# One row of 1024 keys per head, and one transfer per part for the later pairs' keys

## The chip, the cores and the metric

The kernel runs on the 8 cores of one Trainium2 chip. Every core runs the same program on data of its own: cores 0 to 3 work on the first of two sequences, cores 4 to 7 on the second. The metric is device time in microseconds (us) of the slowest core. Three runs of the kernel before gave 219.17, 219.9 and 220.52 us, median 219.9 us.

## The reference

The input x has 2 sequences of 1024 tokens with 128 features. The reference is four residual blocks after each other; the change touches the first alone, differential attention:

```
h = layernorm(x)
q = heads(h @ Wq.T) * scaling        # 16 maps (8 heads x 2), 8 features each
k = heads(h @ Wk.T)
v = heads(h @ Wv.T)                  # 8 heads, 16 features each
attn = softmax(q @ k^T + causal mask)            # 1024 x 1024 per map
w = attn[map 0] - lambda * attn[map 1]           # per head
x = x + normalise(w @ v) * gain @ Wo.T
```

Behind it come a mixture of experts (8 experts, the best one is taken and weighed by its gate), a causal linear attention with an exponential feature map and its feed-forward layer, and the same mixture of experts again.

## The kernel before, in words

Tokens lie in 8 tiles of 128; a **half** is 4 tiles (512 tokens, `W5`). Heads are taken two at a time: a **pair** (`PAIR` = 2 heads, `NPAIR` = 4 pairs). Pair 0 is "first", pairs 1 to 3 are "later".

*Operands.* Projected queries and keys of a half are cut into three bf16 parts whose sum is the fp32 value (`PARTS` = 3). VectorE and ScalarE take turns at this: clamp (L1312, VectorE), first part (L725, ScalarE), remainder (L1316, VectorE), second part (L725), third part (L1320, VectorE). The semaphore `s_cut[n][qk]` counts these five steps for half n, keys (qk = 1) or queries (qk = 0); parts 0, 1 and 2 exist at counts 2, 4 and 5. The parts lie in `QP`, one partition per feature of a head. The matrix products want them otherwise: six terms of every feature on neighbouring partitions (`TERMS` = 6, `PITCH` = 8). DMAs from SBUF to SBUF do this re-placing: `load_operands` (L414) issues one DMA per term, so 3, 2 and 1 for the three key parts, 6 in all for one half and one group of heads. A transfer for pair 0 has 32 KB, one for the later pairs 96 KB. `Kop` holds the keys as `[P, NG, HEADS, W5]`: the half is the outer index, the head the inner one, so a head's two halves of keys lie apart.

*Who issues them.* The keys are issued on SP's queue (L495 to L500) in this order: half 0 pair 0, half 0 later pairs, half 1 pair 0, half 1 later pairs, 24 transfers. Behind them on SP come `place_maxima(0)` (L487) and the later ones. The queries of half 0 are issued by POOL (L564 to L568, 6 of 32 KB and 6 of 96 KB), those of half 1 by ScalarE (L745 to L749, the same numbers). Each transfer adds 16 to a semaphore: `s_ldk[n][later]` for keys, `s_ldq[n][later]` for queries.

*Attention.* There are twelve steps (`STEPS`): tiles 0 to 3 for the four pairs (steps 0 to 3), then tiles 4 and 5, then 6 and 7. TensorE, VectorE, ScalarE and POOL all follow one order written out by hand (`ISSUE`, L23); its letters are:

- A: `score_group`, scores of one query tile (L943, with the mask of the diagonal, L950); VectorE takes their maximum over the keys (`maximum`, L1338).
- T: the maxima of a step are split in three by POOL (L593 to L599), transposed (L999), copied by VectorE (L1349) and sent by SP into spare rows of `Qop` (`place_maxima`, L487), so that the next product subtracts them.
- B: `score_item`, the scores once more with the keys on the partitions (L970); ScalarE takes the exponential (L763).
- P: `outputs`, the exponentials times the values (L991). H and others: the end of a head.

The order begins "AAAAAAAATAAAABABATB". Step 0 has six score groups, numbers 0 to 5 here, so groups 6 and 7 already belong to step 1 (pair 1). TensorE runs all of this in order. `score_group` waits at the first group of each step for `s_ldk[half][pair > 0]` and `s_ldq[half][pair > 0]` (L934, L935). Between groups the ring of two score buffers holds TensorE back until VectorE has read one (`s_ring`). Groups before the first B are padded with one product whose result nobody reads (`keep_busy`, L1016).

Two memsets on POOL (L530) fill `Kop` ahead of the loads, one for each half.

Of the kernel before, what the change touches and what calls it, by code (L numbers as in the profile page):

```python
# [43 lines left out]
P = 128  # L44
# [6 lines left out]
GT = 4  # L51
# [153 lines left out]
def hybrid_kernel(nc, x_d, pick_d, wqT_d, wkT_d, wvT_d, woT_d, lam_d, bwq_d, bwk_d, bwv_d, bwo_d, omT_d,  # L205
                  w1_d, b1_d, w2_d, b2_d, gam_d, bet_d, rw_d, rb_d, ew_d, eb_d, out_d):
    ctx = ExitStack()
    with ctx:
# [8 lines left out]
        arena = sb("arena", [P, 15360])  # L217
        E = sb("E", [P, ESLOTS, 2 * PAIR, W5])
        Qop = sb("Qop", [P, NG, HEADS, W5], bf16)
        Kop = sb("Kop", [P, NG, HEADS, W5], bf16)  # L220
        Vu = sb("Vu", [P, HEADS, TB, 32])
        NP = sb("NP", [P, len(STEPS), 2, 2, PAIR, GT])
        NM = sb("NM", [P, len(STEPS), 2, PAIR, GT])
# [190 lines left out]
        def load_operands(queue, n, qk, part, later, done):  # L414

            heads = slice(PAIR, HEADS) if later else slice(0, PAIR)
            rows = slice(FIRST_ROWS, P) if later else slice(0, FIRST_ROWS)
            for t in range(TERMS)[PART_TERMS[qk][part]]:
                queue.dma_start((Qop, Kop)[qk][t:P:PITCH, n, heads, :],
                                QP[rows, qk, part, n * W5:(n + 1) * W5]).then_inc(done, 16)  # L420

        def place(k, n):

# [32 lines left out]
        def _(sp):  # L456
# [37 lines left out]

            for n in range(NG):  # L495
                sp.wait_ge(s_clear[n], 2)
                for later in range(2):
                    for part in range(PARTS):
                        sp.wait_ge(s_cut[n][1], (2, 4, 5)[part])
                        load_operands(sp, n, 1, part, later, s_ldk[n][later])  # L500
            for s in range(len(STEPS)):
                place_maxima(s)
                if s == 3:
# [11 lines left out]
        def _(pool):  # L515
# [11 lines left out]
            pool.memset(half_c[:, :], -0.5).then_inc(s_cst, 1)  # L527
            pool.memset(zero_c[:, :], 0.0).then_inc(s_zero, 1)
            for n in range(NG):
                pool.memset(Kop[:, n, :, :].bitcast(fp32), TWO_ONES).then_inc(s_clear[n], 1)  # L530

            def rsqrt(out, var, tmp, eps, done):

# [356 lines left out]
        def _(pe):  # L890
# [35 lines left out]
            def score_group(n):  # L926
# [4 lines left out]
                if n == 0:  # L931
                    pe.wait_ge(s_oz, CLEARED)
                if n == 0 or GROUPS[n - 1][0] != s:
                    pe.wait_ge(s_ldk[half][pair > 0], 16 * TERMS)  # L934
                    pe.wait_ge(s_ldq[half][pair > 0], 16 * TERMS)  # L935
                first = buffer("A", n)
                if n < EARLY_GROUPS:
# [2 lines left out]
                for j, x in enumerate(heads):  # L940
                    for h in range(2):
                        r = slice(HALF * h, HALF * (h + 1))
                        last = pe.matmul(ps[:, first + h, j * width:(j + 1) * width],  # L943
                                         Qop[r, i // GT, PAIR * pair + x, i % GT * P:(i % GT + 1) * P],
                                         Kop[r, k0 // W5, PAIR * pair + x, 0:width], start=True, stop=not diag)
                    for k in range(2 * diag):
                        for h in range(2):
                            r = slice(HALF * h, HALF * (h + 1))
                            at = (j + 1) * width - P + HALF * k
                            last = pe.matmul(ps[:, first + h, at:at + HALF], tri_rows[r, k, :], tri_keys[r, k, :],  # L950
                                             start=False, stop=k == 1)
                last.then_inc(s_a, 1)

            def score_item(m):
# [12 lines left out]
                for j, x in enumerate(heads):  # L967
                    for h in range(2):
                        r = slice(HALF * h, HALF * (h + 1))
                        last = pe.matmul(ps[:, B_BANKS[(2 * m + h) % len(B_BANKS)], j * width:(j + 1) * width],  # L970
                                         Kop[r, kt // GT, PAIR * pair + x, kt % GT * P:(kt % GT + 1) * P],
                                         Qop[r, half_of(s), PAIR * pair + x, c1 - width:c1], start=True, stop=True)
                        if x == heads[-1]:
                            last.then_inc(s_b, 1)
# [38 lines left out]
            def keep_busy(bank, n):  # L1013

                for _ in range(n):
                    pe.matmul(ps[:, bank, :], identb[:, :], Kop[:, 0, 0, :], start=True, stop=True)  # L1016

            def transpose_heads(g, k, bank):
                pe.wait_ge(s_hn, k + 1)
# [681 lines left out]
```

## Time and profile before

| | |
|---|---|
| median of 3 runs | 219.9 us (219.17 to 220.52) |
| the profiled execution, its own time | 220.29 us |
| its span, first to last instruction, slowest core (core 6) | 218.3 us |
| spans of all cores | 212.8 to 218.3 us |
| TensorE products busy | 184.9 us (85%) |
| VectorE busy | 162.7 us (75%) |
| ScalarE busy | 129.5 us (59%) |
| POOL busy | 95.0 us (44%) |
| DMA, all queues, mean | 27 GB/s |

The profile shows one execution on its slowest core, core 6 here, and rows of the other cores are named as such. Starts are us from the first instruction of that core. A time in square brackets behind a row is how long the engine was idle before it, and what released it. "SPq", "POOLq" and "ACTq" are DMA issues on these queues: the duration of such a row is that of issuing, not of the transfer.

### The profile page before, as it was taken

What the parts mean: (1) busy time and instruction counts of PE and PEld (TensorE: products, weight loads), DVE (VectorE), ACT (ScalarE), POOL (GpSimd) and SP (SyncE); (2) the same over time, 40 slices, a digit from 0 to 9 for tenths busy, and PEclk for the clock granted to TensorE, in tenths of its full rate; (3) what the DMA queues carried; (4) which work ended last, traced back from release to release, by engine and by line L of the source; (5) the groups of instructions that cost most, each with busy time, mean ns of one, the idle gap of its engine ahead of it and who ended that gap; (6) DMA issues with size and microseconds to landing.
All of it is one profiled execution on the core that took longest, in us unless ns stands there. A gap on an engine that the chain in (4) does not pass through costs nothing.

```text
span 218.3 us, 4836 instructions; the slowest of 8 cores (212.8 to 218.3 us)
## 1 busy us (share of the span) xinstructions
PE 184.9 (85%) x1763; PEld 100.8 (46%) x1767; DVE 162.7 (75%) x371; ACT 129.5 (59%) x321; POOL 95.0 (44%) x234
## 2 busy tenths in 40 slices
PE   7576969799899899799999999799999599777980
PEld 7434324335434345344444453553455288663640
DVE  3859777899998997989898964747998752343265
ACT  5047200866875788787979879638886625511323
POOL 7649543844486844643464516171253121001100
PEclk9969555999999999999999999999999967999998
DMA  4005891000221300000000000000000000000000
GB/s 131 18 12 150 201 203 33 6 0 5 56 94 34 80 0 5 1 5 5 1 3 1 4 6 0 3 0 2 0 0 3 2 0 0 0 3 0 0 0 24
DMA packets 8414, 5.95 MB, mean 27 GB/s; under 512 B 2560, under 2 KB 7816, under 8 KB 8392
## 3 DMA queue, kind: packets, MB, share of 16 engines
q1 hardware_dynamic: 6232, 3.74, 6.9%
q10 hardware_dynamic: 1488, 1.05, 2.1%
q0 software_dynamic: 672, 0.86, 1.7%
q8 instruction: 14, 0.23, 0.4%
q14 instruction: 8, 0.07, 0.1%
HBM read 2.27 MB, written 0.13 MB: 11 GB/s over the span
## 4 chain that ended last, share of the span: by engine, by line
PE 45%; DVE 31%; ACT 8%; POOL 6%; issue 5%; DMA 3%; POOLq 0%; ACTq 0%; DVEq 0%
DVE NP L1338 12%; PE ps L991 8%; DVE NM L1338 6%; PE ps L943 6%; PE ps L970 5%; PE ps L1070 4%; PE ps L1140 3%; ACT arena L841 2%; ACT E L763 2%; DMA X<-x 2%; DVE arena L1285 2%; PE ps L1016 2%; DVE st L1277 2%; PE ps L1009 2%; ACT E L816 2%
## 5 line engine op out<-in xcount | busy, mean ns | idle before, releaser
L763 ACT ACTIVATE E<-ps 128x512 f32<-128x512 f32 (+2 forms) x160 | 80.0, 555 | 36.3 <-PE ps L970 34.6
L1338 DVE TENSOR_REDUCE NP<-ps 128x2 f32<-128x1024 f32 (+3 forms) x56 | 61.3, 1142 | 0.9 <-PE ps L950 0.5
L991 PE MATMUL ps<-E,Vu 128*32 128x256 f32 (+3 forms) x576 | 42.3, 388 | 0.0
L943 PE MATMUL ps<-Kop,Qop 64*128 64x512 bf16 (+3 forms) x192 | 32.4, 354 | 7.7 <-DVE NP L1338 3.1
L970 PE MATMUL ps<-Qop,Kop 64*128 64x256 bf16 (+3 forms) x288 | 29.9, 276 | 2.4 <-ACT E L763 1.9
L607 POOL TENSOR_SCALAR_AFFINE_SELECT E<-E 128x512 f32<-128x512 f32 x32 | 20.2, 635 | 19.6 <-ACT E L763 19.5
L1338 DVE TENSOR_REDUCE NM<-ps 128x2 f32<-128x1024 f32 (+3 forms) x24 | 24.1, 1044 | 4.5 <-PE ps L950 4.3
L841 ACT ACTIVATE arena<-ps,WG 128x128 f32<-128x128 f32 x64 | 17.7, 379 | 6.0 <-PE ps L1070 5.3
L943 PEld LDWEIGHTS ps<-Kop,Qop 64*128 64x128 bf16 x192 | 9.8, 96 | 21.9 <-issue 9.2
L1070 PE MATMUL ps<-ew,arena 128*128 128x512 f32 x40 | 19.9, 608 | 0.0
L991 PEld LDWEIGHTS ps<-E,Vu 128*32 128x32 f32 x576 | 13.2, 108 | 12.8 <-issue 6.1
L970 PEld LDWEIGHTS ps<-Qop,Kop 64*128 64x128 bf16 x288 | 10.1, 94 | 19.2 <-ACT E L763 13.1
L534 POOL TENSOR_SCALAR ve<-mv 128x2 f32<-128x2 f32 (+2 forms) x10 | 3.0, 298 | 35.9 <-DVE mv L1280 35.8
L650 POOL TENSOR_TENSOR arena<-arena,half_c 128x4 f32<-128x4 f32 (+1 forms) x12 | 14.7, 1226 | 2.1 <-DVE arena L1383 1.2
L950 PEld LDWEIGHTS ps<-tri_keys,tri_rows 64*128 64x128 bf16 x256 | 12.7, 105 | 4.9 <-issue 2.3
L950 PE MATMUL ps<-tri_keys,tri_rows 64*128 64x64 bf16 x256 | 14.6, 205 | 0.0
L1016 PE MATMUL ps<-Kop,identb 128*128 128x512 bf16 x27 | 10.3, 464 | 1.1 <-DVE NM L1338 0.8
L688 POOL TENSOR_SCALAR E<-E 128x256 f32<-128x256 f32 x7 | 3.2, 456 | 17.4 <-ACT E L816 17.1
L1009 PE MATMUL ps<-pick,arena 128*128 128x68 f32 x64 | 9.5, 281 | 0.6 <-DVE MT L1349 0.2
L1009 PEld LDWEIGHTS ps<-pick,arena 128*128 128x128 f32 x64 | 8.1, 191 | 3.5 <-DVE NP L1338 1.5
L535 POOL TENSOR_TENSOR rstd<-ve,half_c 128x2 f32<-128x2 f32 (+2 forms) x10 | 8.8, 879 | 0.8
L1070 PEld LDWEIGHTS ps<-ew,arena 128*128 128x128 f32 x40 | 6.7, 190 | 5.2 <-issue 5.0
(178 smaller groups left out, 281.1 us busy)
## 6 DMA issues: line engine op xcount, KB each, us to landing
Kop<-arena SPq DMA_DIRECT2D x12, 96.0 KB, 3.6
Qop<-arena POOLq DMA_DIRECT2D x6, 96.0 KB, 3.4
Qop<-arena ACTq DMA_DIRECT2D x6, 96.0 KB, 3.8
ew<-f_ew SPq DMA_DIRECT2D x1, 512.0 KB, 3.9
w<-b_w SPq DMA_DIRECT2D x2, 256.0 KB, 3.1
Kop<-arena SPq DMA_DIRECT2D x12, 32.0 KB, 2.6
X<-x SPq DMA_DIRECT2D x1, 256.0 KB, 4.8
X<-x ACTq DMA_DIRECT2D x1, 256.0 KB, 5.2
```

Of the source, the lines that this page charges most:

```text
L607: pool.affine_select(out=diag, in_=diag, compare_op=ALU.is_ge, fill=0.0, base=0, pattern=[[0, 2 * PAIR], [1, P]], channel_multiplier=-1).t ...
L650: pool.tensor_tensor(MI[:, k, 0:PAIR * tiles_in(k)], MV[:, k, 0:PAIR * tiles_in(k)], half_c[:, 0:PAIR * tiles_in(k)], ALU.pow).then_inc(s_ ...
L763: act.activation(dst, src.rearrange("p (x q) -> p x q", x=len(heads)), ACT.Exp, scale=SCORE_SCALE).then_inc(s_exp, 1)
L841: last = act.activation(EO[:, n % RING, e, :], ps[:, 2 * (n % RING) + b, e % EH * D:(e % EH + 1) * D], ACT.Copy, scale=WG[:, g, j, e:e + 1])
L943: last = pe.matmul(ps[:, first + h, j * width:(j + 1) * width], Qop[r, i // GT, PAIR * pair + x, i % GT * P:(i % GT + 1) * P], Kop[r, k0 / ...
L950: last = pe.matmul(ps[:, first + h, at:at + HALF], tri_rows[r, k, :], tri_keys[r, k, :], start=False, stop=k == 1)
L970: last = pe.matmul(ps[:, B_BANKS[(2 * m + h) % len(B_BANKS)], j * width:(j + 1) * width], Kop[r, kt // GT, PAIR * pair + x, kt % GT * P:(k ...
L991: last = pe.matmul(ps[col:col + 32, PV_BANK, c1 - width:c1], Vu[:, PAIR * STEPS[s][0] + x, kt, :], E[:, row % ESLOTS, 2 * x + h, c1 - widt ...
L1009: last = pe.matmul(ps[:, bank, q * 2 * PAIR * (VD + 1):(q + 1) * 2 * PAIR * (VD + 1)], OT[:, k % 2, c0 + q * P:c0 + (q + 1) * P], pick[:, ...
L1016: pe.matmul(ps[:, bank, :], identb[:, :], Kop[:, 0, 0, :], start=True, stop=True)
L1070: pe.matmul(ps[:, first + b, :], FXT[:, t * P:(t + 1) * P], ew[:, b * EH:(b + 1) * EH, :].rearrange("p e d -> p (e d)"), start=False, stop ...
L1338: dve.tensor_reduce(to[:, :, heads[0]:heads[-1] + 1, i - t0], ps[:, first:first + 2, 0:len(heads) * (k1 - k0)].rearrange("p h (x w) -> p h ...
```

## The change

`Kop` becomes `[P, HEADS, S]`: a head's 1024 keys lie in one row. The keys of pair 0 are transferred as before, 6 DMAs of 32 KB for each half. Those of pairs 1 to 3 are no longer transferred for each half: one DMA per term takes all 1024 columns, 6 DMAs of 192 KB, issued on SP's queue behind the keys of pair 0 of half 1 (`for part in range(PARTS * n)`: none at n = 0, all three parts at n = 1). All of them count on `s_ldk[0][1]`, and every step of a later pair waits for that one. SP issues 18 key transfers in place of 24. The memsets write the same elements in a strided form, and the matrix products read the same elements in the new places. The queries and everything else stay.

```
-        Kop = sb("Kop", [P, NG, HEADS, W5], bf16)
+        Kop = sb("Kop", [P, HEADS, S], bf16)
...
             for t in range(TERMS)[PART_TERMS[qk][part]]:
-                queue.dma_start((Qop, Kop)[qk][t:P:PITCH, n, heads, :],
-                                QP[rows, qk, part, n * W5:(n + 1) * W5]).then_inc(done, 16)
+                if qk == 0:
+                    queue.dma_start(Qop[t:P:PITCH, n, heads, :],
+                                    QP[rows, 0, part, n * W5:(n + 1) * W5]).then_inc(done, 16)
+                else:
+                    cols = slice(0, S) if later else slice(n * W5, (n + 1) * W5)
+                    queue.dma_start(Kop[t:P:PITCH, heads, cols], QP[rows, 1, part, cols]).then_inc(done, 16)
...
             for n in range(NG):
                 sp.wait_ge(s_clear[n], 2)
-                for later in range(2):
-                    for part in range(PARTS):
-                        sp.wait_ge(s_cut[n][1], (2, 4, 5)[part])
-                        load_operands(sp, n, 1, part, later, s_ldk[n][later])
+                for part in range(PARTS):
+                    sp.wait_ge(s_cut[n][1], (2, 4, 5)[part])
+                    load_operands(sp, n, 1, part, 0, s_ldk[n][0])
+                for part in range(PARTS * n):
+                    load_operands(sp, n, 1, part, 1, s_ldk[0][1])
...
-                pool.memset(Kop[:, n, :, :].bitcast(fp32), TWO_ONES).then_inc(s_clear[n], 1)
+                pool.memset(Kop[:, :, n * W5:(n + 1) * W5].bitcast(fp32), TWO_ONES).then_inc(s_clear[n], 1)
...
-                    pe.wait_ge(s_ldk[half][pair > 0], 16 * TERMS)
+                    pe.wait_ge(s_ldk[half if pair == 0 else 0][pair > 0], 16 * TERMS)
...
-                                         Kop[r, k0 // W5, PAIR * pair + x, 0:width], start=True, stop=not diag)
+                                         Kop[r, PAIR * pair + x, k0:k1], start=True, stop=not diag)
...
-                                         Kop[r, kt // GT, PAIR * pair + x, kt % GT * P:(kt % GT + 1) * P],
+                                         Kop[r, PAIR * pair + x, kt * P:(kt + 1) * P],
...
-                    pe.matmul(ps[:, bank, :], identb[:, :], Kop[:, 0, 0, :], start=True, stop=True)
+                    pe.matmul(ps[:, bank, :], identb[:, :], Kop[:, 0, 0:W5], start=True, stop=True)
```

## Rows read from the trace of the kernel before

**Rows 1.** The page, core 6: shares of the chain of waits, by engine and line.

```profile
PE 45%; DVE 31%; ACT 8%; POOL 6%; issue 5%; DMA 3%; POOLq 0%; ACTq 0%; DVEq 0%
```

**Rows 2.** Two stretches of attention: busy us, granted clock, DMA share, GB/s.

```profile
37.00:80.00 43.00, 38.02 (x503) 17.94 (x499) 40.42 (x54) 30.89 (x65) 28.23 (x75) 0.97 0.13 35
80.00:130.00 50.00, 47.54 (x665) 22.70 (x662) 44.04 (x65) 42.29 (x87) 23.49 (x59) 1.00 0.01 3
```

**Rows 3.** The chain of waits ahead of group 0: start, us, what.

```profile
18.88 2.71 DMA Qop<-arena
21.59 0.44 issue
```

**Rows 4.** TensorE in order of time: groups 0 and 6, first B.

```profile
22.03 0.47 PE L943 MATMUL ps<-Kop,Qop 64*128 64x512 bf16 x2 [2.28 <-DMA Qop<-arena]
...
29.50 0.61 PE L943 MATMUL ps<-Kop,Qop 64*128 64x512 bf16 x2 [0.85 <-DVE NM L1338]
...
37.20 0.61 PE L970 MATMUL ps<-Qop,Kop 64*128 64x512 bf16 x2
```

**Rows 5.** SP's queue in order of time: the 24 key transfers.

```profile
13.83 16.82 SPq L419 DMA_DIRECT2D Kop<-arena  x24
```

**Rows 6.** Tile Kop, SP: the later pairs' keys of half 0.

```profile
L419 SPq DMA_DIRECT2D Kop<-arena x6: 590/603/612, 18.3 to 21.5; - x6
DMA to landing us min/median/max: 2.4/3.6/4.7
```

**Rows 7.** ScalarE and VectorE in order of time: cutting half 1, keys ahead of queries.

```profile
18.41 1.22 ACT L725 CAST arena<-arena 128x512 bf16<-128x512 f32 x2 [1.44 <-DVE arena L1312]
19.78 1.22 ACT L725 CAST arena<-arena 128x512 bf16<-128x512 f32 x2 [0.16 <-DVE arena L1316]
20.43 1.29 DVE L1320 TENSOR_TENSOR arena<-arena 128x512 bf16<-128x512 f32 x2
```

**Rows 8.** The core's 16 DMA engines by stretch, columns as in Rows 2.

```profile
22.00:24.00 2.00, 1.83 (x14) 0.72 (x14) 1.35 (x2) 0.95 (x9) 1.75 (x5) 0.55 1.00 248
24.00:26.00 2.00, 1.96 (x12) 0.59 (x14) 1.95 (x2) 0.00 (x0) 1.03 (x6) 0.50 1.04 219
28.00:30.00 2.00, 1.15 (x19) 0.79 (x19) 1.43 (x2) 0.00 (x0) 0.35 (x2) 0.50 0.99 241
30.00:32.00 2.00, 1.67 (x14) 0.55 (x10) 1.75 (x2) 0.00 (x0) 1.56 (x6) 0.50 1.13 224
```

**Rows 9.** DMA, 26 to 31 us in 40 slices of 0.125 us: GB/s.

```profile
GB/s 90 148 58 123 131 41 139 58 90 156 41 16 8 8 8 16 49 188 246 320 279 295 279 279 328 287 303 221 213 189 205 180 172 188 172 205 205 246 262 262
```

**Rows 10.** ScalarE's first DMA issue in order of time; its 96 KB ones.

```profile
21.65 0.62 ACTq L419 DMA_DIRECT2D Qop<-arena  x1
L419 ACTq DMA_DIRECT2D Qop<-arena x6: 607/628/1336, 26.1 to 30.4; - x6
```

**Rows 11.** POOL's six 32 KB query transfers: issue to landing.

```profile
L419 POOL DMA_DIRECT2D Qop<-arena x6: 501/503/770, 16.1 to 18.9; - x6
DMA to landing us min/median/max: 1.7/1.9/2.7
```

**Rows 12.** Core 7: cutting half 1, group 6 on TensorE; core 5: group 6.

```profile
16.36 1.22 ACT L725 CAST arena<-arena 128x512 bf16<-128x512 f32 x2 [1.44 <-DVE arena L1312]
26.62 0.61 PE L943 MATMUL ps<-Kop,Qop 64*128 64x512 bf16 x2
25.36 0.39 PE L943 MATMUL ps<-Kop,Qop 64*128 64x512 bf16 x2
```

**Rows 13.** Spans of cores 5 and 7; their first B on TensorE.

```profile
core 5: 212.8 us, clock 0.971
core 7: 217.3 us, clock 0.933
32.85 0.61 PE L970 MATMUL ps<-Qop,Kop 64*128 64x512 bf16 x2 [0.37 <-DMA Qop<-MT]
34.30 0.49 PE L970 MATMUL ps<-Qop,Kop 64*128 64x512 bf16 x2
```

## The prediction

> **What bounds the kernel now.** I read the page's chain of waits first: TensorE and VectorE hold three quarters of it, DMA 3% [rows 1]. The stretches say the same: in the first 43 us of attention's main part TensorE is busy 38.0 us and VectorE 40.4, in the next 50 us 47.5 and 44.0 [rows 2]. There is hardly any idle time there in which a late start could be made up. So what counts is when attention gets going, and there the chain runs through DMA: the last of POOL's 32 KB query transfers takes 2.71 us from issue to landing, TensorE starts 0.44 us behind it at 22.03 [rows 3], after 2.28 us of idling [rows 4]. Then come the six groups of step 0, paced by VectorE's maxima, and the first group of step 1, number 6, starts at 29.50; its releaser is VectorE [rows 4]. Group 6 is the first reader of a later pair's keys. Now they are there in good time: SP issued the six transfers of half 0 from 18.3 to 21.5, and the slowest landed 4.7 us after its issue [rows 6], that is by 26.2, 3.3 us ahead of group 6.
>
> **The change part by part, on core 6.** *The wait of group 6.* It moves from six transfers of half 0 to six that also carry half 1, and these can't be issued before half 1 is cut. The key casts of half 1 are the first of each two: they end at 18.41 + 0.61 = 19.02 and 19.78 + 0.61 = 20.39, and the third part is the first of two subtractions, 20.43 + 0.64, rounded 21.1 [rows 7]. SP issues one transfer each 0.64 us (18.3 to 21.5 is five intervals) [rows 6]. Pair 0 of half 0 is through at 18.3. So pair 0 of half 1 goes out at 19.05, 19.7, 20.3, then 20.95 and 21.6, then 22.2, and the new 192 KB transfers at 22.85, 23.5, 24.1, 24.8, 25.4 and 26.05. What was issued first at 18.3 goes out 4.5 us later, with twice the bytes.
>
> *When they land.* Lightly loaded, a 32 KB transfer lands 1.7 to 1.9 us after issue [rows 11]; I take 1.5 of it as the time until data flows (estimate), so from 24.4. They are 6 x 192 KB = 1180 kB. ScalarE issues the query transfers of half 1 beside them: the first at 21.65, in steps of about 0.64 (628 ns median) [rows 10], so without hold-ups the seventh, the first of 96 KB, goes out at 25.5 and flows from 27.0. In loaded stretches all queues together moved 248, 219, 241 and 224 GB/s [rows 8], mean 233; I take 236, a little above, since the pieces get longer. From 24.4 to 27.0 that is 614 kB, less the last four 32 KB query transfers (131 kB) 483 kB, and 697 kB of keys are left. Against them stand 590 kB of queries. If both queues share by bytes, both end at about 27.0 + (697 + 590)/236 = 32.5. If they share by pieces, of 2 KB for keys and 1 KB for queries, keys get two thirds, 157 GB/s: 27.0 + 4.4 = 31.4. Nothing in the trace decides, so I take the middle, 31.9; with the 0.44 of [rows 3] group 6 starts at 32.3 in place of 29.5: **+2.8 us**.
>
> By arbitration as the Trainium skill has it ("DMA: Bandwidth & Descriptors", section "Queues, rings and completion order": an engine goes round between the queues it has work for, packet by packet) the earlier of the two ends would hold. No row here shows it for pieces of different length.
>
> *Bounds of this term.* Fast end: the best slices after a pause show 279 to 328 GB/s [rows 9]. With 300 and two thirds, 780 - 131 = 649 kB flow before 27.0 and 531 kB at 200: 29.65, group 6 at 30.1, +0.6. Slow end: 219 and equal shares: 438 kB before 27.0, then (742 + 590)/219 = 6.1: 33.1, group 6 at 33.5, +4.0.
>
> *What stands behind the wait.* TensorE runs in order: groups 6 and 7, then the transposition of step 0's maxima (T), then groups 8 to 11, then the first B. VectorE's maxima of them, POOL's splits and SP's transfer of the maxima all follow later; ScalarE's exponentials wait for B. SP's queue itself is not late: its last key transfer goes out at 26.05 instead of about 30.1 (13.83 + 16.82 less one issue) [rows 5]. The distance from group 6 to the first B, 29.50 to 37.20 [rows 4], is VectorE's and TensorE's work in turn and moves as it is. I give back 0.2 us: the maxima's transfer finds emptier DMA engines, and B waited for it on core 5 by 0.37 us [rows 13].
>
> *Is the start passed on to the end?* From first B to the last instruction core 6 needs 218.3 - 37.2 = 181.1 us, core 5 212.8 - 32.85 = 179.9, core 7 217.3 - 34.3 = 183.0 [rows 4, 13]. Starts 4.4 us apart between 5 and 6 give ends 5.5 us apart: nothing is made up. So the shift counts in full.
>
> *The other cores.* On core 7 the cutting runs 2.05 us ahead of core 6 (16.36 against 18.41), so the same ladder gives group 6 at 30.25, and it stood at 26.62 [rows 12]: +3.6, span 217.3 + 3.4 = 220.7. Core 6 gives 218.3 + 2.6 = 220.9. The slowest core is still about core 6, and its shift is that of the time.
>
> *What the change saves.* The early DMAs of later keys no longer run beside POOL's first query transfers: of these the median lands after 1.9 us, the slowest 2.7 [rows 11]. At most 0.9 us is gained for group 0. It is worth nothing as long as group 6 waits for its keys; it is the gain where that wait does not come. Six issues fewer on SP (6 x 0.64 us) are hidden, as SP waits for the maxima anyway. The memsets' strided form and the products' new addresses I cost at nothing: the same elements in runs of 1 KB; the memsets end well before the first load, which needs the cut, and if they took 20% longer nobody would wait. Should products read slower from the new rows, by 1%, it would cost 1 to 2 us; nothing points at it, since each product still reads the same contiguous row.
>
> **Sum:** +2.8 - 0.2 = +2.6 us on the profiled execution (220.29 us, 2.0 us more than its span): 222.9. That execution lies 0.4 us above the median of 219.9, so against the median: **222.5 us**, +1.2%. What can be told from no change is about 1%, 2.2 us.
>
> **Rivals.**
> A. *Keys as early as their issue lets them.* If DMA moves 2 KB pieces so fast that only the issue counts, the last transfer lands 2.4 us after 26.05 (the fastest 96 KB one) [rows 6]: 28.4. Group 0 is up to 0.9 earlier, so group 6 could start at 28.6: no wait on core 6, 217.4. On core 7 the keys land at 26.4, group 6 starts at 26.8 against 26.62, span 217.5. The time would be 219.1, 0.8 us faster. It decides at about 28.2 for the landing on core 6. For it: the slices above 300 [rows 9] and longer pieces. Against it: the stretches of 2 us never pass 248 [rows 8], and ScalarE's queries still come in between. Chance 0.17.
> The Trainium skill ("DMA: Bandwidth & Descriptors", section "Specifications") puts the ceiling at 435 GB/s; with it 1180 kB would take 2.7 us and this rival would hold. The trace does not agree so far: its loaded stretches stay near 240.
> B. *The wait comes, but is made up.* Small idle pieces of TensorE in attention (5 us of 43) [rows 2] swallow most of it: 220.5. The three cores' distances speak against it. Chance 0.10.
> C. *The wait costs clock too.* The granted clock is at half from 22 us on [rows 8]. If TensorE's pause keeps it there 3.4 us longer once B has begun, products of 0.61 us instead of the 0.39 of core 5 [rows 12] add 3.4 x (1 - 0.39/0.61) = 1.2 us: 223.7. Against it: core 6 has half clock throughout from group 6 to B and core 5 does not, with 7.7 (29.50 to 37.20) and 7.5 us (25.36 to 32.85) between them [rows 4, 12, 13]. Chance 0.13.
> D. That the change does not do what it says is out: group 6 waits for all six transfers, and none is issued before half 1 is cut.
>
> **How the numbers follow.** Forecast 0.60, A 0.17, B 0.10, C 0.13. The forecast's own range, with both ends of the DMA term, is 220.3 to 223.7. The range 219.1 to 223.7 takes in A, B and C's centre. Slower by over 1% needs a shift above 2.2: two thirds of the forecast (0.41) and nearly all of C (0.13): 0.54. Faster by over 1% has no mechanism, 0.03. Within 1%: 0.43.
>
> **What would show it.** In the changed profile TensorE's idle time ahead of group 6 should be 2 to 4 us with DMA Kop as releaser, SP's last key transfer issued near 26 and landing 5 to 6 us later, the first B at 39 to 40 on core 6's pattern, and 180 to 183 us from there to the end. If the releaser of group 6 is still VectorE, A holds; if B starts late and the span does not grow, B; if the distance from B to the end grows with half clock, C. I am wrong if keys land within 3.5 us of their issue.

## The result, and the profile after

The changed kernel takes 224.42 us in the median of 4 runs: 222.5, 224.33, 224.51 and 234.45 us. In some executions, as in the one of 234.45 us, a part of the chip is slower, and the ratios and the times of the experiments below (medians) leave these out; the profiled executions of e6 and e8 are such ones and serve for distances alone. The kernel before took 219.53 us in the runs beside it. The ratio is 1.021, with a 95% interval of 1.011 to 1.031: some 4.7 us slower. Forecast were 222.5 us (+2.6) and a range up to 223.7. The direction and the mechanism were as forecast, the size was not, and the time lies above the range.

The profiled execution took 224.51 us. Its slowest core is core 2, with a span of 222.8 us. The page's chain of waits, by engine and by line:

```profile
PE 42%; DVE 31%; ACT 9%; DMA 5%; issue 4%; POOL 4%; SPq 2%; POOLq 0%; ACTq 0%; DVEq 0%
DVE NP L1343 12%; PE ps L996 8%; PE ps L975 5%; PE ps L948 5%; DVE NM L1343 5%; PE ps L1075 4%; DMA Kop<-arena 3%; PE ps L1145 3%; DMA X<-x 2%; ACT arena L846 2%; ACT E L768 2%; SPq L424 2%; DVE arena L1290 2%; DVE st L1282 2%; PE ps L1014 2%
```

Two things have grown against [rows 1]: the key transfers (`DMA Kop<-arena`, 3% of 222.8 us) and SP's issuing of them (SPq L424, 2%). Lines have moved by 5: L943 is now L948, L970 is L975, L1016 is L1021, L1312 is L1317, L1338 is L1343. The chain around the wait, in order of time (start, us, what):

```profile
24.39 0.60 SPq L424
25.00 0.04 issue
25.04 1.15 SPq L424
26.19 0.04 issue
26.23 6.14 DMA Kop<-arena
32.37 0.05 issue
32.42 0.61 PE ps L1021
```

SP issues the six transfers one after the other, the last at 26.23, and that one needs 6.14 us to land. TensorE in order of time on the same core, with the padding product ahead of group 0, the one ahead of group 6 and group 6 itself, and the first B:

```profile
20.34 0.38 PE L1021 MATMUL ps<-Kop,identb 128*128 128x512 bf16 x1 [0.99 <-DMA Qop<-arena]
...
32.42 0.61 PE L1021 MATMUL ps<-Kop,identb 128*128 128x512 bf16 x1 [6.25 <-DMA Kop<-arena]
32.96 0.61 PE L948 MATMUL ps<-Kop,Qop 64*128 64x512 bf16 x2
...
40.65 0.62 PE L975 MATMUL ps<-Qop,Kop 64*128 64x512 bf16 x2
```

In [rows 4] TensorE idled for 0.85 us ahead of group 6, until VectorE had read a buffer; here it stands still for 6.25 us until the keys are there (4.8 to 7.1 us on the eight cores, where the prediction named 2 to 4). DMA by stretches of the same core (columns as in [rows 8]):

```profile
20.00:22.00 2.00, 1.46 (x14) 0.61 (x14) 1.96 (x3) 2.00 (x17) 2.00 (x5) 1.00 0.72 203
22.00:24.00 2.00, 1.05 (x10) 0.42 (x11) 2.00 (x3) 0.56 (x5) 1.51 (x6) 1.00 0.79 235
24.00:26.00 2.00, 1.77 (x33) 0.99 (x32) 1.98 (x3) 0.00 (x0) 0.90 (x5) 1.00 0.92 250
26.00:28.00 2.00, 0.17 (x10) 0.04 (x2) 1.23 (x2) 0.00 (x0) 0.49 (x3) 0.89 1.07 237
28.00:30.00 2.00, 0.00 (x0) 0.00 (x0) 0.00 (x0) 0.00 (x0) 1.62 (x5) 0.50 1.09 234
30.00:32.00 2.00, 0.00 (x0) 0.00 (x0) 0.00 (x0) 0.00 (x0) 1.78 (x6) 0.50 1.10 227
```

The last two columns are the busy share of the DMA engines and what they move. From 24 us on the engines are full (0.92 to 1.10) and move 227 to 250 GB/s, hardly more than with pieces of 1 KB (219 to 248 in [rows 8]). The second to fifth numbers behind the stretch are TensorE's products and weight loads, VectorE and ScalarE: from 28 to 32 us all of them rest. Behind the wait, attention runs as before (compare with [rows 2]):

```profile
40.00:83.00 43.00, 37.65 (x500) 18.03 (x503) 40.68 (x54) 30.68 (x65) 28.03 (x74) 0.99 0.15 35
83.00:133.00 50.00, 47.53 (x662) 22.59 (x658) 44.03 (x65) 42.31 (x86) 23.78 (x60) 1.00 0.01 3
```

Cores begin their work up to 3 us apart. To compare kernels I count from a core's first clamp (the first L1312 of VectorE; on core 2 of the changed kernel that is L1317 at 12.85):

```profile
12.85 0.69 DVE L1317 TENSOR_SCALAR arena<-ps 128x512 f32<-128x512 f32 x1 [0.88 <-PE ps L912]
```

The table holds, for each profiled execution, the medians over the 8 cores of such distances in us, worked out from the starts and landings in the traces. "Keys" is when the last transfer that group 6 waits for has landed. "Half clock" is the time between 18 and 60 us after the core's first instruction in which TensorE's granted clock was 1.2 instead of 2.4 GHz. Each row is one execution, and the half clock differs from one to the next: e1 issues all transfers as the kernel before does and has 10.2 us of it, not 17.1.

| kernel | group 0 | keys | group 6 | first B | first B to end | half clock |
|---|---|---|---|---|---|---|
| before | 8.2 | 13.1 | 15.3 | 22.6 | 181.4 | 17.1 |
| changed | 7.8 | 19.7 | 20.3 | 27.8 | 180.6 | 13.7 |
| e1 layout only | 8.3 | 13.1 | 14.6 | 22.4 | 180.1 | 10.2 |
| e2 late half 0 | 7.8 | 17.4 | 18.0 | 25.7 | 180.8 | 12.0 |
| e3 late queries held back | 7.8 | 18.1 | 18.7 | 26.4 | 179.8 | 13.7 |
| e7 all queries held back | 7.8 | 17.6 | 18.2 | 25.7 | 181.2 | 12.0 |
| e4 short pieces | 7.8 | 21.9 | 22.5 | 30.1 | 180.6 | 17.1 |
| e5 busy wait | 7.8 | 19.0 | 19.4 | 26.9 | 181.4 | 6.8 |
| e8 keys after first queries | 7.8 | 15.0 | 15.5 | 23.1 | 180.7 | 10.2 |
| e6 before plus busy | 8.2 | 13.2 | 16.2 | 22.6 | 180.9 | 2.7 |
| e9 busy before group 0 | 8.4 | 13.9 | 14.7 | 22.1 | 180.9 | 6.8 |
| e10 busy, and four more | 8.4 | 14.0 | 15.5 | 22.1 | 178.9 | 0 |
| e11 busy, and eight more | 8.4 | 13.9 | 16.4 | 23.2 | 180.3 | 3.4 |

Read the first two rows: group 0 is 0.4 us earlier, the keys are 6.6 us later, group 6 is 4.9 us later, the first B 5.2 us, and the way from there to the end differs by less between the kernels (0.8 us) than between the cores of one (179 to 183 us).

That spread is mostly TensorE's clock. Besides the stretch at the start, the clock falls on some cores a second time, mostly between 171 and 183 us, for 3.4 to 10.2 us. Core 3 of the kernel before has it and needs 182.1 us from first B to the end; core 1 of e10 has no half clock in either place and needs 179.0:

```profile
170.00:184.00 14.00, 12.61 (x53) 11.16 (x54) 5.60 (x21) 5.43 (x19) 2.79 (x6) 0.63 0.00 0
170.00:184.00 14.00, 10.88 (x72) 9.63 (x73) 6.35 (x24) 7.08 (x25) 2.56 (x6) 1.00 0.00 0
```

Of the 104 cores in the 13 profiled executions, 24 have none between first B and 205 us, and all 24 need 178.4 to 179.3 us for that way (the eleven with 10.2 us of it at the second place 181.8 to 182.9), whether first B came 21.6 us behind the first clamp (core 1 of e10, 179.0) or 30.0 us (core 0 of e4, 179.1).

### The profile page after: what moved, and what is told of

Read it like the earlier page. It is cut to its first block, busy times and chain, and to the rows that moved or that the text cites. A ratio compares the mean times of both kernels' runs of the same rounds, so it can differ in the third digit from the quotient of the medians.

```text
span 222.8 us, 4834 instructions; the slowest of 8 cores (217.3 to 222.8 us)
## 1 busy us (share of the span) xinstructions
PE 183.9 (83%) x1767; PEld 101.6 (46%) x1767; DVE 162.3 (73%) x371; ACT 129.6 (58%) x321; POOL 95.6 (43%) x234
## 4 chain that ended last, share of the span: by engine, by line
PE 42%; DVE 31%; ACT 9%; DMA 5%; issue 4%; POOL 4%; SPq 2%; POOLq 0%; ACTq 0%; DVEq 0%
DVE NP L1343 12%; PE ps L996 8%; PE ps L975 5%; PE ps L948 5%; DVE NM L1343 5%; PE ps L1075 4%; DMA Kop<-arena 3%; PE ps L1145 3%; DMA X<-x 2%; ACT arena L846 2%; ACT E L768 2%; SPq L424 2%; DVE arena L1290 2%; DVE st L1282 2%; PE ps L1014 2%
## 5 line engine op out<-in xcount | busy, mean ns | idle before, releaser
L1343 DVE TENSOR_REDUCE NP<-ps 128x2 f32<-128x1024 f32 (+3 forms) x56 | 61.3, 1142 | 0.9 <-PE ps L955 0.5
L948 PE MATMUL ps<-Kop,Qop 64*128 64x512 bf16 (+3 forms) x192 | 30.9, 340 | 4.6 <-DVE NP L1343 3.1
L975 PE MATMUL ps<-Qop,Kop 64*128 64x256 bf16 (+3 forms) x288 | 29.7, 275 | 3.3 <-ACT E L768 2.3
L1343 DVE TENSOR_REDUCE NM<-ps 128x2 f32<-128x1024 f32 (+3 forms) x24 | 23.9, 1043 | 8.4 <-PE ps L955 8.2
L612 POOL TENSOR_SCALAR_AFFINE_SELECT E<-E 128x512 f32<-128x512 f32 x32 | 20.2, 638 | 19.4 <-ACT E L768 19.4
L846 ACT ACTIVATE arena<-ps,WG 128x128 f32<-128x128 f32 x64 | 17.8, 380 | 5.9 <-PE ps L1075 5.2
L1075 PE MATMUL ps<-ew,arena 128*128 128x512 f32 x40 | 19.9, 608 | 0.0
L948 PEld LDWEIGHTS ps<-Kop,Qop 64*128 64x128 bf16 x192 | 9.7, 95 | 20.9 <-issue 8.1
L975 PEld LDWEIGHTS ps<-Qop,Kop 64*128 64x128 bf16 x288 | 10.0, 94 | 20.0 <-ACT E L768 13.3
L996 PEld LDWEIGHTS ps<-E,Vu 128*32 128x32 f32 x576 | 13.2, 108 | 12.8 <-issue 6.3
L1021 PE MATMUL ps<-Kop,identb 128*128 128x512 bf16 x31 | 10.6, 425 | 9.4 <-DMA Kop<-arena 6.3
L655 POOL TENSOR_TENSOR arena<-arena,half_c 128x4 f32<-128x4 f32 (+1 forms) x12 | 14.7, 1227 | 2.1 <-DVE arena L1388 1.2
L955 PEld LDWEIGHTS ps<-tri_keys,tri_rows 64*128 64x128 bf16 x256 | 12.0, 99 | 4.0 <-issue 0.9
L955 PE MATMUL ps<-tri_keys,tri_rows 64*128 64x64 bf16 x256 | 13.7, 197 | 0.0
L598 POOL CAST M<-NM 128x8 bf16<-128x8 f32 (+1 forms) x12 | 2.3, 194 | 18.7 <-issue 9.2
```

Of the source, the lines that this page charges most:

```text
L612: pool.affine_select(out=diag, in_=diag, compare_op=ALU.is_ge, fill=0.0, base=0, pattern=[[0, 2 * PAIR], [1, P]], channel_multiplier=-1).t ...
L655: pool.tensor_tensor(MI[:, k, 0:PAIR * tiles_in(k)], MV[:, k, 0:PAIR * tiles_in(k)], half_c[:, 0:PAIR * tiles_in(k)], ALU.pow).then_inc(s_ ...
L846: last = act.activation(EO[:, n % RING, e, :], ps[:, 2 * (n % RING) + b, e % EH * D:(e % EH + 1) * D], ACT.Copy, scale=WG[:, g, j, e:e + 1])
L996: last = pe.matmul(ps[col:col + 32, PV_BANK, c1 - width:c1], Vu[:, PAIR * STEPS[s][0] + x, kt, :], E[:, row % ESLOTS, 2 * x + h, c1 - widt ...
L1021: pe.matmul(ps[:, bank, :], identb[:, :], Kop[:, 0, 0:W5], start=True, stop=True)
L1075: pe.matmul(ps[:, first + b, :], FXT[:, t * P:(t + 1) * P], ew[:, b * EH:(b + 1) * EH, :].rearrange("p e d -> p (e d)"), start=False, stop ...
```

## The experiments

**e1: the layout alone.** The changed kernel's `Kop` and all its readers, with the old 24 transfers in the old order:

```
-                    cols = slice(0, S) if later else slice(n * W5, (n + 1) * W5)
+                    cols = slice(n * W5, (n + 1) * W5)
...
-                for part in range(PARTS):
-                    sp.wait_ge(s_cut[n][1], (2, 4, 5)[part])
-                    load_operands(sp, n, 1, part, 0, s_ldk[n][0])
-                for part in range(PARTS * n):
-                    load_operands(sp, n, 1, part, 1, s_ldk[0][1])
+                for later in range(2):
+                    for part in range(PARTS):
+                        sp.wait_ge(s_cut[n][1], (2, 4, 5)[part])
+                        load_operands(sp, n, 1, part, later, s_ldk[n][later])
...
-                    pe.wait_ge(s_ldk[half if pair == 0 else 0][pair > 0], 16 * TERMS)
+                    pe.wait_ge(s_ldk[half][pair > 0], 16 * TERMS)
```

> The new rows of 1024 keys, with the old 24 transfers in the old order (half 0 later pairs at once, behind half 0 pair 0). Theory W (group 6 waits for keys that are issued late, behind half 1, with twice the bytes, and the wait is passed on): the layout costs nothing, so the time is that of the kernel before, 219.5 us within 1, and group 6 starts on VectorE's release. Rival L (layout: products read slower from the new rows, or the strided memsets are late): a good part of the 4.9 us is here already, 222 us or more, and attention's products take longer than 276 and 354 ns in the mean.

Measured: 219.81 us, ratio 1.001 (0.998 to 1.005). The groups by line show products no longer than before (354 and 276 ns there, a part of them at the lower clock):

```profile
L947 PE MATMUL ps<-Kop,Qop 64*128 64x512 bf16 (+3 forms) x192 | 30.3, 334 | 4.8 <-DVE NP L1342 3.1 <-DVE NM L1342 1.2
L974 PE MATMUL ps<-Qop,Kop 64*128 64x256 bf16 (+3 forms) x288 | 29.5, 273 | 2.8 <-ACT E L767 1.9 <-DMA Qop<-MT 0.4
```

So neither the rows of 1024 keys nor the strided memsets cost anything. All of the loss is in what is transferred when.

**e2: the late issue alone.** The kernel before, with its 96 KB transfers, half 0's later pairs moved behind half 1's pair 0:

```
             for n in range(NG):
                 sp.wait_ge(s_clear[n], 2)
-                for later in range(2):
-                    for part in range(PARTS):
-                        sp.wait_ge(s_cut[n][1], (2, 4, 5)[part])
-                        load_operands(sp, n, 1, part, later, s_ldk[n][later])
+                for part in range(PARTS):
+                    sp.wait_ge(s_cut[n][1], (2, 4, 5)[part])
+                    load_operands(sp, n, 1, part, 0, s_ldk[n][0])
+            for n in range(NG):
+                for part in range(PARTS):
+                    load_operands(sp, n, 1, part, 1, s_ldk[n][1])
```

> The old layout and the old 96 KB transfers per half, only moved: half 0 pair 0, half 1 pair 0, half 0 later pairs, half 1 later pairs; group 6 waits for half 0's alone. It separates the late issue from the doubled bytes. Theory W: the last of the six is issued at the same place as in the changed kernel and lands 3 to 3.5 us later in place of 6.1, so group 6 starts 2.5 to 3 us earlier than in the changed kernel and the time is 221.3 to 222.0. If lateness of issue alone made the loss: 224.4. If doubled bytes alone: 219.5.

Measured: 222.47 us, ratio 1.011 (1.007 to 1.016), 0.5 us above what was expected; group 6 is 2.7 us later than in the kernel before and 2.3 us earlier than in the changed one. TensorE waits 4.5 us for it on core 2, where the chain is:

```profile
24.93 0.60 SPq L419
25.57 2.25 SPq L419
27.86 0.60 SPq L419
28.50 0.60 SPq L419
29.14 3.27 DMA Kop<-arena
```

The last transfer lands in 3.27 us in place of 6.14. One issue in the middle takes 2.25 us and not 0.6; more of that below. So the late issue makes about half of the loss (2.7 of 4.9 us), and the doubled bytes behind it the other half.

**e3: without ScalarE's 96 KB queries beside the keys.**

```
             for later in range(2):
+                if later:
+                    act.wait_ge(s_ldk[0][1], 16 * TERMS)
                 for part in range(PARTS):
                     act.wait_ge(s_cut[1][0], (2, 4, 5)[part])
```

> The changed kernel, with ScalarE issuing its six 96 KB query transfers of half 1 only once the later pairs' keys have landed (they are needed at step 4 only, and ScalarE has nothing else to do before the first exponential). Theory W with shared DMA engines: the keys' 1180 kB flow at about 236 GB/s alone, land some 2.6 us earlier, time 221.8. Rival Q (a queue has a pace of its own that the other queue does not disturb, or the last transfer's 6.1 us are latency): keys land as before, 224.4.

Measured: 223.53 us, ratio 1.019 (1.014 to 1.024). Group 6 starts 1.5 us earlier than in the changed kernel, not 2.6. The sharing is real, but the expectation took all 590 kB of queries for bytes that stand ahead of the keys. If the queries have a third of the rate, as the packets below show, some 350 kB of them go beside the last 697 kB of keys, which is 1.5 us at 236 GB/s (estimate). A part of the saving is lost to a gap; the stretches on core 4, columns as above:

```profile
22.00:24.00 2.00, 1.77 (x21) 0.83 (x21) 1.98 (x3) 0.00 (x0) 0.96 (x6) 1.00 0.86 233
24.00:26.00 2.00, 0.47 (x13) 0.28 (x12) 1.53 (x2) 0.00 (x0) 0.24 (x2) 0.96 0.61 178
26.00:28.00 2.00, 0.00 (x0) 0.00 (x0) 0.00 (x0) 0.00 (x0) 1.56 (x6) 0.50 0.96 251
```

Between 24 and 26 us the engines are busy for 61% only: SP's fourth issue came 2.1 us after its third (24.13 after 22.07), so there was not enough to move.

**e7: without any of ScalarE's queries beside the keys.** The same wait, ahead of all twelve.

> The changed kernel, with all twelve query transfers of half 1 on ScalarE held back until the later pairs' keys have landed: nothing runs beside them but what POOL has left over. Theory W (one shared DMA rate of some 236 GB/s): against e3 another 197 kB are out of the way, 0.8 us, so group 6 starts 17.9 us behind the first clamp instead of 18.7. If the order of issue bounds them by now, it stays at 18.7.

A single run: 221.37 us; group 6 at 18.2, where 17.9 was expected. Against e3 it is 0.5 us, of 0.8 expected. With nothing of half 1's queries beside them, the keys still land 4.5 us later than in the kernel before: that much is the late issue, SP's pace and the twofold bytes by themselves.

**e4: the same bytes in pieces of 1 KB.** Each 192 KB transfer as two of 96 KB, one for each half.

```
-                    cols = slice(0, S) if later else slice(n * W5, (n + 1) * W5)
-                    queue.dma_start(Kop[t:P:PITCH, heads, cols], QP[rows, 1, part, cols]).then_inc(done, 16)
+                    for half in (range(NG) if later else (n,)):
+                        cols = slice(half * W5, (half + 1) * W5)
+                        queue.dma_start(Kop[t:P:PITCH, heads, cols], QP[rows, 1, part, cols]).then_inc(done, 16)
...
-                    pe.wait_ge(s_ldk[half if pair == 0 else 0][pair > 0], 16 * TERMS)
+                    pe.wait_ge(s_ldk[half if pair == 0 else 0][pair > 0], 16 * TERMS * (NG if pair else 1))
```

> The changed kernel, each 192 KB transfer issued as two of 96 KB, one per half, one behind the other: the same bytes in pieces of 1 KB, 12 issues. If pieces of 2 KB gain DMA rate or a larger share against ScalarE's 1 KB pieces, keys now land 1 to 1.5 us later (about when ScalarE's queries do), time 225.5 to 226. If only bytes count, they land within 0.5 us of the changed kernel, 224.4 within 0.7.

Measured: 227.35 us, ratio 1.039 (1.030 to 1.047), and neither expectation: the keys land 2.3 us later. On core 1 TensorE waits 8.2 us; the end of its chain, and two stretches ahead of it:

```profile
32.39 4.18 DMA Kop<-arena
```

```profile
26.00:28.00 2.00, 1.77 (x21) 0.80 (x21) 1.98 (x3) 0.00 (x0) 0.93 (x5) 1.00 0.71 199
28.00:30.00 2.00, 0.44 (x13) 0.28 (x12) 1.50 (x2) 0.00 (x0) 0.28 (x2) 1.00 0.64 182
```

The last issue is at 32.39; the twelve take 3.9 us more than six (17.8 against 13.9 us behind the first clamp, medians), and the last one lands in 4.18 instead of 6.14. This experiment changed the length of the pieces and the number of issues together, and the trace shows a part of each. As long as SP's queue has little beside it, its issues set the pace: the engines are busy for 71% and 64% only in the two stretches, since an issue of 98 kB each 0.63 us is 156 GB/s at most for that queue. Once ScalarE's 96 KB transfers flow too, the keys have a smaller share of the rate. From 30 to 35 us on core 1 SP's queue (q1) and ScalarE's (q10) moved, in packets, MB and share of the engines' time:

```profile
q1 hardware_dynamic: 665, 0.59, 54.5%
q10 hardware_dynamic: 573, 0.50, 48.2%
```

That is 54% of their bytes for the keys, where the longer pieces of the changed kernel had 64% (see below). How the 2.3 us divide between issues and share no run separates.

**e5: TensorE busy while it waits.** The changed kernel; group 6 takes its buffer first, runs nine products that nobody reads, and then waits.

```
+                first = buffer("A", n)
+                if n == 6:
+                    keep_busy(first, 9)
                 if n == 0 or GROUPS[n - 1][0] != s:
                     pe.wait_ge(s_ldk[half if pair == 0 else 0][pair > 0], 16 * TERMS)
                     pe.wait_ge(s_ldq[half][pair > 0], 16 * TERMS)
-                first = buffer("A", n)
```

> The changed kernel, with nine products whose result nobody reads (128x512, 0.39 to 0.61 us each) run by TensorE behind group 5, while it would idle for the keys; they end at about or before the keys' landing. Theory W (only the late start counts): group 6 and the first B start where they did in the changed kernel within 0.5 us, and the time is 224.4 within 1. Rival C (the pause also costs clock later on): TensorE stays busy, half clock ends earlier or does not come, and the time falls by 1 us or more, 223 or less, from a shorter stretch between group 6 and the end.

Measured: 223.21 us, ratio 1.015 (1.009 to 1.021), against 1.021 (1.011 to 1.031): the intervals overlap, so the time settles nothing. The trace of core 1:

```profile
25.14 2.12 PE L1023 MATMUL ps<-Kop,identb 128*128 128x512 bf16 x9 [0.52 <-DVE NM L1345]
30.30 0.39 PE L1023 MATMUL ps<-Kop,identb 128*128 128x512 bf16 x1 [3.04 <-DMA Kop<-arena]
30.62 0.39 PE L950 MATMUL ps<-Kop,Qop 64*128 64x512 bf16 x2
```

Group 6 runs at full clock now on six of the eight cores (0.39 us and not 0.61), the half clock shrinks from 13.7 to 6.8 us, and the way to the first B from 7.7 to 7.3 us in the median. So the pause does cost some clock, a few tenths of a us up to B. (Group 6 itself was 0.9 us earlier than in the changed kernel's execution, as the keys landed 0.7 us earlier in this one.)

**e6: a known delay in the kernel before.** The same edit with eight products, all transfers as they were.

> The kernel before, all transfers as they were, with eight such products between group 5 and group 6: a known delay of group 6 without any wait for DMA, 3.1 us at full clock or 4.9 at half (less about 0.6 that TensorE waited for VectorE there anyway). Theory W: the first B and the end move by just that much, time 219.9 plus 2.5 to 4.3, and 180 to 183 us from first B to the end as in all kernels so far. If the work behind made up for delays (rival B), the time would move by less than half of the delay.

Measured: 218.47 us, ratio 0.995 (0.990 to 1.000). My theory expected 2.5 to 4.3 us more, and that is refuted. The products were cheaper than I took them for, nine in 2.12 us, but even the delay that they made was not passed on: group 6 was delayed by 0.9 us against the execution before (16.2 against 15.3) and by 1.6 against the one of e1 (14.6), but the first B came when it had always come. Core 1, in order of time; then the stretches of core 1, here and in the kernel before:

```profile
25.04 2.12 PE L1018 MATMUL ps<-Kop,identb 128*128 128x512 bf16 x9 [0.52 <-DVE NM L1340]
27.09 0.39 PE L945 MATMUL ps<-Kop,Qop 64*128 64x512 bf16 x2
...
33.20 0.38 PE L972 MATMUL ps<-Qop,Kop 64*128 64x512 bf16 x2
```

```profile
20.00:30.00 10.00, 6.67 (x70) 2.98 (x66) 7.99 (x10) 0.77 (x7) 6.21 (x21) 1.00 0.84 202
30.00:40.00 10.00, 6.89 (x107) 3.65 (x107) 9.33 (x14) 5.52 (x12) 5.67 (x26) 1.00 0.16 32
```

```profile
20.00:30.00 10.00, 7.08 (x71) 3.02 (x69) 8.91 (x13) 0.65 (x6) 5.57 (x20) 0.83 0.80 190
30.00:40.00 10.00, 8.20 (x81) 4.12 (x81) 7.75 (x9) 4.55 (x10) 6.06 (x26) 0.55 0.20 43
```

The granted clock is 1.00 in both stretches, where the same core had 0.83 and 0.55. Two things made room for the delay. One is the clock: from group 6 to the first B it takes 6.1 us on the four cores at full clock throughout, and 7.7 us on the three cores of the kernel before at half clock throughout (6.4 and 7.6 in the medians). So TensorE's clock, not VectorE alone, sets the pace of the groups ahead of B. The other is a wait that the kernel before has on its five other cores: ahead of the first B TensorE idles 0.25 to 0.69 us for SP's transfer of the maxima, here on core 4, and in e6 one core alone still waits there:

```profile
34.28 0.39 PE L970 MATMUL ps<-Qop,Kop 64*128 64x512 bf16 x2 [0.69 <-DMA Qop<-MT]
```

**e8: the change's gain without its loss.** The kernel before; SP issues half 0's later keys once pair 0's queries have landed.

```
                 for later in range(2):
+                    if later and n == 0:
+                        sp.wait_ge(s_ldq[0][0], 16 * TERMS)
                     for part in range(PARTS):
```

> The kernel before, with one wait more on SP: the later pairs' keys of half 0 are issued only when pair 0's queries have landed. It keeps the one thing that the change gained (group 0 starts 0.3 to 0.4 us earlier, 7.80 us behind the first clamp instead of 8.2) without its loss. The keys are then issued from 7.5 to 10.7 us behind the first clamp and should land by 14 (3.3 us behind the last issue), where group 6 could start at 14.2 to 14.9. Theory W: group 6 0.3 us earlier than in the kernel before or equal, time 219.5 to 220.0, not to be told from before. If the keys land later than that: up to 1 us slower.

Measured: 219.5 us, ratio 0.997 (0.992 to 1.001). Group 0 is 0.4 us earlier, but the keys land at 15.0 instead of the 14 expected, and group 6 now waits for them. The gain is given back; no difference can be measured.

**e9, e10, e11: products ahead of group 0 and group 6.** After e6 the question was whether clock is to be had for little. The kernel before with two fp32 products (128x512) ahead of group 0, where TensorE idles anyway (e9: the first three added lines below), and with four or eight products more between groups 5 and 6 (e10 as below; e11 has 8 for the 4).

```
+                if n == 0:
+                    for _ in range(2):
+                        pe.matmul(ps[:, 0, :], ident[:, :], XT[:, 0:W5], start=True, stop=True)
+                first = buffer("A", n)
+                if n == 6:
+                    keep_busy(first, 4)
                 if n == 0 or GROUPS[n - 1][0] != s:
                     pe.wait_ge(s_ldk[half][pair > 0], 16 * TERMS)
                     pe.wait_ge(s_ldq[half][pair > 0], 16 * TERMS)
-                first = buffer("A", n)
```

> The kernel before with two products whose result nobody reads (fp32, 128x512, about 0.6 us each) ahead of group 0, where TensorE idles 1.8 to 2.3 us for the queries. Theory K (TensorE's idling ahead of group 0 and between the first groups is what brings the half clock of 10 to 17 us there, and the clock is worth time from group 6 on): the stretch at half clock is shorter, the way from group 6 to the first B shorter than 7.6 us, time 218.5 to 219.3. Rival (the clock there does not matter, as my prediction took from the cores' distances): 219.9.

> As e9, and four products of 0.22 to 0.6 us between group 5 and group 6. Theory K: nearly no half clock, group 6 delayed by at most 0.8 us, from there to the first B about 6.2 us as in e6, so first B some 0.7 us earlier than in the kernel before: 218 to 219. Rival: the delay of group 6 stays, 220.5.

> As e10 with eight products. Theory K: surely no half clock, but group 6 is delayed by the 0.9 us seen in e6, so first B as in the kernel before; what is gained then lies behind the first B: 218.5 to 219.5. Rival: 220.5 to 221.

Measured: e9 218.39 us, ratio 0.997 (0.993 to 1.001); e10 218.63 us, ratio 0.995 (0.991 to 0.998); e11 219.78 us, ratio 1.001 (0.997 to 1.006). So e10 is faster than both kernels, by 0.5% against the one before, no more than e6 showed without the products ahead of group 0; e9 can't be told from the kernel before, and e11's eight products cost what their clock brings (first B 23.2 us behind the clamp, 22.6 before). The mean granted clock of all cores in the timed runs was 0.962 in the kernel before and 0.982, 0.969, 0.979 and 0.979 in e6, e9, e10 and e11. The profiled execution of e10 (216.49 us, the fastest of its runs) is a good case rather than a typical one: 0.980 to 0.996 on its cores, against 0.933 to 0.971 in that of the kernel before and up to 0.988 in other executions of it. It shows where the time comes from: first B is 0.5 us earlier, and the way from there to the end is 178.9 us and not 181.4, as no core has the second stretch at half clock.

## Why the prediction was right or wrong

- **The mechanism** was right: group 6 waits, its releaser is DMA Kop, it is the later pairs' transfers behind half 1's cut, and rival A (no wait, a gain of up to 0.9 us) did not come. TensorE's idling ahead of group 6 was 4.8 to 7.1 us and not the 2 to 4 named as the sign. Group 0's gain came (0.4 us) and was worth nothing. The layout was rightly costed at nothing (e1).
- **SP's ladder** was right at its head: the first 192 KB transfer goes out 3.84 us after half 1's first key cast (22.47 against 18.02 + 0.61 on core 2), forecast 3.83. Its end was 0.6 us late there and 1.0 in the median core, since one issue on each core took 1.2 to 2.0 us.
- **The base** is the step that failed most plainly: "The slowest core is still about core 6, and its shift is that of the time". I measured the shift against core 6 of one execution. That core reached group 6 17.1 us behind its first clamp, after half clock for 3.4 us at 12.0 us, during its projections, and a group 0 that came 9.6 us behind the clamp and not 8.2; the seven others reached group 6 at 14.5 to 15.4. When all wait for keys, such lateness disappears in the wait: in the changed kernel all eight are at 19.2 to 20.4. So the term +2.8 is 4.9 us in the median. Counted from core 6's first clamp (12.39), I forecast group 6 at 19.9, and 20.3 came: the place was nearly right, in part by luck (core 6's late cutting put the first issue 0.8 us too late, and the landing was too short), and the start of the distance was wrong. My own reckoning for core 7 gave 3.6; its landing was 1.0 us short of the median (18.7 against 19.7), and with that the sum would have been 4.6.
- **The landing** is a mis-sized term. Forecast was 9.05 us from the first issue to the last landing; the cores have 9.1 to 10.2, median 9.5 (core 2: 32.37 - 22.47 = 9.9), inside my bounds (10.25). I let the keys flow from 1.5 us after their issue, and left out what still stood ahead of them: on core 2 half 0's 96 KB queries on POOL's queue landed until 24.4 and the last 32 KB key transfer at 25.0. The held issue came on top. The keys' share was not the error. From 28 to 30 us on core 2, when SP's queue (q1) and ScalarE's 96 KB queries (q10) both had work, and from 30 to 32 us (q0 is POOL's), they moved, in packets, MB and share of the engines' time:

```profile
q1 hardware_dynamic: 175, 0.30, 66.1%
q10 hardware_dynamic: 193, 0.17, 42.7%
...
q10 hardware_dynamic: 421, 0.37, 90.3%
q0 software_dynamic: 86, 0.06, 14.1%
q1 hardware_dynamic: 16, 0.02, 5.5%
```

  The queues took turns nearly packet for packet (175 against 193), so the keys' longer packets had 64% of the bytes, about the two thirds that were one of my two cases. The Trainium skill ("DMA: Bandwidth & Descriptors", section "Queues, rings and completion order") has an engine go round between its queues packet by packet. The trace agrees with it, and so does e4, where packets of equal length gave 54%. What no term of mine had is the end: on core 2 the last 25 kB of keys start from 30.0 us on, and the last landing comes 2.4 us later (1.5 to 2.5 on the eight cores, and 1.1 to 1.5 in e3, without the 96 KB queries beside). The semaphore of the six transfers counts to 96, and its last step comes 0.1 to 1.1 us behind the one before it; on core 2 they are at 31.30 and 32.37. That one DMA engine lagged behind the others fits this, but is not shown. The total rate was right: 227 to 250 GB/s measured, 236 taken. The ceiling of 435 GB/s in the Trainium skill ("DMA: Bandwidth & Descriptors", section "Specifications") was not approached with pieces of 2 KB either.
- **The 0.2 us given back** did not come: group 6 to first B takes 7.7 us, 7.6 before. The wait for the maxima that it was to come from is gone on all eight cores, but they go this way at half clock for 6.7 to 7.7 us.
- **Passed on to the end** was right for waits: over the kernels before, changed and e1 to e4, first B lies between 22.4 and 30.1 us, and the way from there to the end has medians of 179.8 to 181.4 us without any trend; at equal clock it is the same within 0.9 us whenever B comes (178.4 to 179.3). Rival B is out.
- **The clock (rival C)** was argued away with a wrong reading. I took core 5 for one at full clock between group 6 and B. Its clock was at half from 29.6 us on for 10 us, which is 3.3 of the 7.5 us, and its B waited another 0.37 us for the maxima. So the 7.5 and 7.7 us of the two cores did not compare full clock with half clock. With full clock and without that wait it is 6.1 us (e6). As a part of this change's loss it stays small: e5 removes a few tenths of a us up to B, and whether more, its time can't tell.

Still open: why one issue on SP and ScalarE is held, why the last of the key transfers' bytes trail by some 2 us, and what makes the clock fall on one core and not on another.

## What to carry to other kernels

Joining two transfers makes both as late as the later source; before joining, ask who reads the first half and how long before the second is ready, and add the second half's bytes to that reader's wait. Size such a wait on several cores, counted from a common event: a core that is late for a reason of its own hides in the wait, and a shift taken from it is too small. A delay of a few us at the start of a pipeline that is full afterwards is paid whole, unless, as in e6, there is room behind it: a wait for something else, or clock that comes back. Before a difference between two cores is read as work, compare their granted clocks.

## What the runs showed of the hardware

DMA from SBUF to SBUF moved 219 to 250 GB/s with the engines full, 219 to 248 in pieces of 1 KB and 227 to 250 in pieces of 2 KB. When the queues of SP and ScalarE both had work, they took turns nearly packet for packet (175 against 193), so the one with packets of 2 KB had 64% of the bytes against packets of 1 KB.

In all profiled executions a DMA issue on SP, on ScalarE's queue or on both at the same moment took 1.0 to 2.4 us and not 0.6, about when an instruction fetch of 16 KB (0.9 to 1.9 us) was under way among the core's DMA transfers (before, core 0: fetch from 23.76 for 1.35 us, issues at 23.90 for 1.53 and 24.26 for 1.18 us; e3, core 4: fetch from 22.16 for 1.54 us, issues at 22.07 for 2.02 and 22.37 for 1.72 us). That the fetch causes it was not tested, and single issues of 1.0 to 1.1 us come without one too (before, core 0: ScalarE at 21.02).

In the kernel before TensorE's granted clock fell to 1.2 GHz on six of the eight cores between 20.7 and 22.3 us, behind 1.3 to 2.3 us of idling ahead of group 0, and on the two others, which had idled 1.3 and 1.5 us there, at 30 us; from 18 to 60 us each core spent 10 to 19 us at that level. With that idling filled (e9) no core fell before 27.9 us. With four short products more (e10) five of eight cores had no half clock at all in this stage, and the whole kernel gained 0.5%. On the way from group 6 to the first B 7.7 us at half clock stood against 6.1 at full; a half clock of 10.2 us at 171 us (before, core 3) came with a way from first B to the end that was 3 us longer than without any.
